# A graph network's third edge stage: one of each slot's 16 gathered tiles made by one-hot matrix products

## What was changed

Tile 4 of each of the 192 full slots is no longer gathered. The whole table is loaded into SBUF once (98 rows to a partition) and split into three bf16 parts whose sum is the float32 value. For each slot, VectorE takes the tile's 128 source numbers, divided by 7, as keys; TensorE spreads them over the partitions with one product by the identity; VectorE compares them with 14 rows of numbers into 14 one-hot matrices (128 x 1792, bf16); TensorE multiplies these by the three parts of the table, 42 products of 224 columns that add up in PSUM; and VectorE picks, of the seven rows found, the right one by a mask and a sum. For slot n's turn the key is made three slots ahead, the one-hots and the products two, and the pick one, each on VectorE before the run sums of the present slot. TensorE's first PSUM stage uses one bank where it alternated between two; the second bank holds the keys and the products. The diff, without the parts that move two groups of semaphores to the builder:

```diff
@@ -63,6 +63,8 @@
 ROW_AT2, ROW_AT3, ROW_SLOT3 = 12, 8, 1
 ROW_REGS = 32
 SP_ROWS, ACT_ROWS = (1, 3), (2, 4)
+HN, HB2 = 14, 7
+HOT3 = 4
 BY_ROW = (1, 2, 3, 4)
 LANES = 2
 NTAB = 2
...
@@ -1801,13 +1802,31 @@
         idx_ready, turned, turned_c, pre, pre_r, mid, mid_r, fin, zready, run_ready, vsteps = (
             sem(s) for s in ("idx_ready3e", "turned3", "turned_c3", "pre", "pre_r", "mid", "mid_r", "fin", "zready",
                              "run_ready3", "vsteps3"))
+        ysb, y_rest = sb("ysb", [P, NB * MSG]), sb("y_rest", [P, NB * MSG])
+        parts_y = [sb(f"y_part{i}", [P, NB * MSG], BF16) for i in range(3)]
+        seq_i, place_i = sb("seq3_i", [P, HB2], I32), sb("place3_i", [P, HN], I32)
+        seq, place = sb("seq3", [P, HB2]), sb("place3", [P, HN])
+        hot_src, hot_key, hot_in = (sb(f"hot3_{s}", [P, NS3 * CHUNKS3]) for s in ("src", "key", "in"))
+        key, mask = sb("key3", [P, 1]), sb("mask3", [P, HB2])
+        hot, picked = sb("hot3", [P, HN, P], BF16), sb("picked3", [P, HB2, MSG])
+        y_loaded, seqs_made, keyed, key_spread, hot_ready, y_found, y_picked, parts_done = (
+            sem(s) for s in ("y_loaded3", "seqs_made3", "keyed3", "key_spread3", "hot_ready3", "y_found3", "y_picked3",
+                             "parts_done3"))
+        psK, psP = k.ps[:, 1, 0:P], k.ps[:, 1, 2 * P:2 * P + HB2 * MSG]
         e32 = ins["edge_attr_32"].rearrange("(p t) f -> p (t f)", p=P)
         Z = k.Z[0:E, :].rearrange("(p t) f -> p (t f)", p=P)
         R3 = k.R3[0:E, :].rearrange("(p t) f -> p t f", p=P)
         LAST = CHUNKS3 - 1
 
         def ps(stage, q):
-            return k.ps[:, LANES * stage + q % LANES, 0:W]
+            return k.ps[:, LANES * stage + (q % LANES if stage else 0), 0:W]
+
+        def after(c, q, m):
+
+            return c + (q + m) // NS3, (q + m) % NS3
+
+        def within(c, q):
+            return not (isinstance(c, int) and c >= CHUNKS3)
 
         def groups(steps):
 
@@ -1838,6 +1857,7 @@
                 fetch_rows(nc, sp, lists[:, :], yg[:, ROW_SLOT3, ROW_AT3 * MSG:(ROW_AT3 + 1) * MSG], ytab, 4 * MSG, by_row)
                 list_rows(c + 1)
 
+            sp.dma_start(ysb[:, :], k.ytab.rearrange("(p b) f -> p (b f)", p=P)).then_inc(y_loaded, 16)
             list_rows(0)
             row_tile(0)
             with sp.Fori(0, LAST) as c:
@@ -1855,13 +1875,16 @@
 
         @block.gpsimd
         def _(pool):
+            pool.iota(seq_i[:, :], pattern=[[1, HB2]], base=0, channel_multiplier=0).then_inc(seqs_made, 1)
+            pool.iota(place_i[:, :], pattern=[[1, HN]], base=0, channel_multiplier=HN).then_inc(seqs_made, 1)
+
             def slot(c, q, steps):
                 hold(pool, idx_ready, NS3 * c + q + 1, k.passed)
                 if not is_first(c):
 
                     hold(pool, pre, NS3 * c + q + 1 - NS3, k.passed)
                 for t in range(steps):
-                    if by_rows(c, q) and t == ROW_AT3:
+                    if within(c, q) and t == HOT3 or by_rows(c, q) and t == ROW_AT3:
                         continue
                     gather(pool, yg[:, q, t * MSG:(t + 1) * MSG], k.ytab, idx[:, q, t:t + 1], got[q])
 
@@ -1879,8 +1902,8 @@
                 n, m = NS3 * c + q, q % LANES
                 behind = lags(c, q, LANES)
                 pe.wait_ge(loaded[q], 32 * c + 32)
-                if behind:
-                    pe.wait_ge(turned_c, n + 1 - LANES)
+                if lags(c, q, 1):
+                    pe.wait_ge(turned_c, n)
                 for a, w in groups(steps):
                     last = nc.tensor.transpose(ps(0, q)[0:w, a:a + P], ea[:, q, a:a + w], k.ident[:, :])
                 last.then_inc(turned, 1)
@@ -1895,7 +1918,9 @@
                         if by_rows(c, q):
                             pe.wait_ge(by_row, 16 * P)
                             pe.sem_clear(by_row)
-                        pe.wait_ge(got[q], 16 * (SL3 - (q == ROW_SLOT3)) * c + 16 * (steps - by_rows(c, q)))
+                        if within(c, q):
+                            pe.wait_ge(y_picked, n + 1)
+                        pe.wait_ge(got[q], 16 * (SL3 - 1 - (q == ROW_SLOT3)) * c + 16 * (steps - within(c, q) - by_rows(c, q)))
                     for g, _ in groups(steps):
                         if a <= g < b:
                             nc.tensor.matmul(ps(1, q)[0:w, g:g + P], zx[:, q, g:g + w], k.ident[:, :],
@@ -1918,11 +1943,36 @@
                                             start=True, stop=True)
                 last.then_inc(fin, 1)
 
+            def spread_key(c, q):
+                pe.wait_ge(keyed, NS3 * c + q + 1)
+                nc.tensor.matmul(psK, key[:, 0:1].to_broadcast([P, P]), k.ident[:, :], start=True, stop=True)\
+                    .then_inc(key_spread, 1)
+
+            def find(c, q):
+                pe.wait_ge(hot_ready, NS3 * c + q + 1)
+                for i in range(HN):
+                    for part in parts_y:
+                        last = nc.tensor.matmul(psP, hot[:, i, :], part[:, i * HB2 * MSG:(i + 1) * HB2 * MSG],
+                                                start=i == 0 and part is parts_y[0], stop=i == HN - 1 and part is parts_y[2])
+                last.then_inc(y_found, 1)
+
             def body(c):
                 for q in range(NS3):
                     slot(c, q, SL3)
-
-            turns(pe, CHUNKS3, body)
+                    for work, m in ((spread_key, 3), (find, 2)):
+                        if within(*after(c, q, m)):
+                            work(*after(c, q, m))
+
+            spread_key(0, 0)
+            pe.wait_ge(parts_done, 1)
+            find(0, 0)
+            spread_key(0, 1)
+            spread_key(0, 2)
+            find(0, 1)
+            body(0)
+            with pe.Fori(1, LAST) as c:
+                body(c)
+            body(LAST)
             for q, steps in enumerate(TAILS3):
                 slot(CHUNKS3, q, steps)
 
@@ -2029,10 +2079,52 @@
                     else:
                         b.then_inc(run_ready, 1)
 
+            def next_key(c, q):
+                copy_at(v, key[:, :], hot_key[:, bass.ds(NS3 * c + q, 1)]).then_inc(keyed, 1)
+
+            def one_hots(c, q):
+                v.wait_ge(key_spread, NS3 * c + q + 1)
+                v.tensor_tensor(hot[:, :, :], over(psK, 1, HN), over(place[:, :], 2, P), ALU.is_equal).then_inc(hot_ready, 1)
+
+            def pick(c, q):
+                s.done(v.tensor_tensor(mask[:, :], seq[:, :], hot_in[:, bass.ds(NS3 * c + q, 1)].to_broadcast([P, HB2]), ALU.is_equal))
+                v.wait_ge(y_found, NS3 * c + q + 1)
+                s.wait(s.n)
+                s.link(v.tensor_tensor(picked[:, :, :], psP.rearrange("p (b f) -> p b f", f=MSG), over(mask[:, :], 2, MSG), ALU.mult))
+                v.tensor_reduce(yg[:, q, HOT3 * MSG:(HOT3 + 1) * MSG], picked[:, :, :].rearrange("p b f -> p f b"), AX.X, ALU.add)\
+                    .then_inc(y_picked, 1)
+
+            def prepare():
+                s.done(v.tensor_copy(hot_src[:, :], k.src_i[:, 0:CHUNKS3 * CH3].rearrange("p (n t) -> p n t", t=SL3)[:, :, HOT3]))
+                v.wait_ge(seqs_made, 2)
+                s.done(v.tensor_copy(seq[:, :], seq_i[:, :]))
+                s.done(v.tensor_copy(place[:, :], place_i[:, :]))
+                s.wait(s.n)
+                s.link(v.tensor_scalar(hot_key[:, :], hot_src[:, :], 1.0 / HB2, -3.0 / HB2, ALU.mult, ALU.add))
+                s.link(v.tensor_scalar(hot_key[:, :], hot_key[:, :], 1.5 * 2.0 ** 23, None, ALU.add))
+                s.link(v.tensor_scalar(hot_key[:, :], hot_key[:, :], -1.5 * 2.0 ** 23, None, ALU.add))
+                next_key(0, 0)
+                s.done(v.scalar_tensor_tensor(out=hot_in[:, :], in0=hot_key[:, :], scalar=-1.0 * HB2, in1=hot_src[:, :],
+                                              op0=ALU.mult, op1=ALU.add))
+                v.wait_ge(y_loaded, 16)
+                s.link(v.tensor_copy(parts_y[0][:, :], ysb[:, :]))
+                s.link(v.tensor_tensor(y_rest[:, :], ysb[:, :], parts_y[0][:, :], ALU.subtract))
+                s.link(v.tensor_copy(parts_y[1][:, :], y_rest[:, :]))
+                v.tensor_tensor(parts_y[2][:, :], y_rest[:, :], parts_y[1][:, :], ALU.subtract).then_inc(parts_done, 1)
+                v.wait_ge(parts_done, 1)
+                one_hots(0, 0)
+                pick(0, 0)
+                next_key(0, 1)
+                one_hots(0, 1)
+                next_key(0, 2)
+
             def body(c):
                 s.fresh()
                 for q in range(NS3):
                     spread_z(c + (q + 1) // NS3, (q + 1) % NS3, SL3)
+                    for work, m in ((pick, 1), (one_hots, 2), (next_key, 3)):
+                        if within(*after(c, q, m)):
+                            work(*after(c, q, m))
                     aggregate(c, q, SL3)
                     v.wait_ge(run_ready, NS3 * c + q + 1)
                     meta(c + 1, q)
@@ -2041,7 +2133,11 @@
                 meta(0, q)
             s.wait(s.n)
```

(13 more changed lines are left out.)

## The computation

```python
row, col = (edge_index[0], edge_index[1])          # src, dst; x is [12500, 64]
m = jnp.concatenate([x[row], x[col], edge_attr], axis=1)
h = jnp.maximum(m @ W1 + b1, 0.0)                  # MSG = 32 columns
h = jnp.maximum(h @ W2 + b2, 0.0)
h = h @ W3 + b3
s = jax.ops.segment_sum(h, col, num_segments=n)
agg_max = jax.ops.segment_max(h, col, num_segments=n)
```

## Baseline

| | before |
|---|---|
| time, median of 3 runs | 12749.02 us (12747.56 to 12751.22) |
| the profiled execution, time | 12744.54 us |
| its span | 12742.7 us |
| Pool busy | 9537.5 us, 75% of the span |
| VectorE busy | 6179.3 us, 48% |
| TensorE matmuls busy | 2970.5 us, 23% |
| ScalarE busy | 1252.9 us, 10% |

### One profiled run, no edit

How to read it: one execution, slowest core, us unless ns; L and a number is a source line. 1 busy time by engine, 2 the same in 40 slices (tenths; PEclk the granted TensorE clock), 3 DMA queues, 4 the chain that set the end, 5 groups by cost and what they waited for, 6 DMA issues and landing times. The chain is left out here.

```text
span 12742.7 us, 117881 instructions
## 1 busy us (share of the span) xinstructions
PE 2970.5 (23%) x12074; PEld 2055.6 (16%) x12074; DVE 6179.3 (48%) x21579; ACT 1252.9 (10%) x3613; POOL 9537.5 (75%) x9956
## 2 busy tenths in 40 slices
PE   2000011111100640000000000013545545545455
PEld 2000011111100320000000000012333333333334
DVE  8877477777743432222222222224555555555555
ACT  3111111111111330000000000000101001011001
POOL 7777777777777767777777777777777777777776
PEclk6555555555555775555555555555555555555556
DMA  6444444444444432222222222222222222222221
GB/s 168 120 118 116 115 127 117 118 116 118 116 119 115 127 120 74 66 66 74 66 70 66 66 66 72 68 52 55 68 67 67 67 68 67 67 67 67 67 67 49
DMA packets 766546, 1107.81 MB, mean 87 GB/s; under 512 B 277264, under 2 KB 383263, under 8 KB 765038
## 3 DMA queue, kind: packets, MB, share of 16 engines
q0 software_dynamic: 328208, 302.76, 12.8%
q1 hardware_dynamic: 257781, 569.91, 12.3%
q10 hardware_dynamic: 179944, 229.99, 6.1%
HBM read 548.77 MB, written 553.01 MB: 86 GB/s over the span
## 5 line engine op out<-in xcount | busy, mean ns | idle before, releaser
L137 POOL DMA_INDIRECT g<-in_edge_attr,idxs x3072 | 2955.4, 962 | 938.3 <-issue 857.1
L137 POOL DMA_INDIRECT yg<-ytab,idx x3077 | 2911.6, 946 | 949.4 <-issue 920.1
L137 POOL DMA_INDIRECT msg<-Y,idx x3025 | 2874.0, 950 | 984.8 <-issue 923.5
L1600 DVE SCALAR_TENSOR_TENSOR run<-run,same,msg 128x64 f32<-128x64 f32 x3125 | 891.0, 285 | 2910.9 <-DMA msg<-Y,idx 2803.4
L611 DVE SCALAR_TENSOR_TENSOR run<-run,sameD 128x80 f32<-128x80 f32 x3072 | 907.9, 296 | 1324.3 <-DMA g<-in_edge_attr,idxs 882.5
L2023 DVE SCALAR_TENSOR_TENSOR run<-run,same,ps 128x32 f32<-128x32 f32 x3125 | 774.7, 248 | 1584.1 <-PE ps L1917 1428.7
L1156 PE MATMUL ps<-tail,before 128*128 128x64 f32 (+2 forms) x10 | 2.8, 421 | 4456.5 <-PEq L1470 3811.3
L1901 PE MATMUL ps<-ident,zx 128*128 128x128 f32 x1564 | 524.8, 439 | 1460.6 <-DMA yg<-ytab,idx 1430.5
L2006 DVE SCALAR_TENSOR_TENSOR zx<-zx,same,zs 128x32 f32<-128x32 f32 x3124 | 793.4, 254 | 135.3 <-DVE anew L1989 28.6
L615 DVE SCALAR_TENSOR_TENSOR runS<-runS,sameS,g 128x64 f32<-128x64 f32 x3072 | 852.4, 277 | 0.1
L1000 PE MATMUL ps<-hot 128*98 128x128 bf16 x3072 | 373.1, 315 | 1816.3 <-DVE hot L718 1816.3
(11 more groups left out here) (356 smaller groups left out, 5893.0 us busy)
## 6 DMA issues: line engine op xcount, KB each, us to landing
R<-run SPq DMA_DIRECT2D x390, 320.0 KB, 2.3
msg<-Y ACTq DMA_DIRECT2D x6400, 0.2 KB
msg<-Y SPq DMA_DIRECT2D x6400, 0.2 KB
R<-run SPq DMA_DIRECT2D x195, 512.0 KB, 3.0
R<-run SPq DMA_DIRECT2D x124, 800.0 KB, 5.3
v<-in_edge_attr ACTq DMA_DIRECT2D x384, 256.0 KB
yg<-ytab SPq DMA_DIRECT2D x6144, 0.1 KB
RA<-runS SPq DMA_DIRECT2D x256, 256.0 KB, 2.9
```

The source lines that it names most:

```text
L137: eng.indirect_dma_start(out=out, out_offset=None, in_=table, in_offset=bass.IndirectOffsetOnAxis(ap=index, axis=0)).then_inc(sem, 16)
L1600: ins_ = v.scalar_tensor_tensor(out=run[:, q, t, :], in0=prev, scalar=same[:, q, t:t + 1], in1=msg[:, q, t, :], op0=ALU.mult, op1=ALU.add)
```

## Forecast, written ahead of the run

Pool's back-to-back gathers were taken to bound the third edge stage; 192 fewer at 1.255 us save 241 us, less some 17 us for late TensorE slots, giving 12,525 us; range 12,500 to 12,680.

## Measured

Faster: a run takes 1.8% less time than it did.

The changed kernel takes 12518.07 us (median of 4 runs, 12515.74 to 12519.05), beside 12750.12 us for the kernel before in the same comparison (4 runs): a ratio of 0.9818, 95% interval 0.9801 to 0.9835. That is 232 us or 1.8% less; the forecast was 12,525 us.

The account below looks back on a forecast made before the run.

Parts of the forecast that it names:

- One gather less in 192 slots is worth 241 us while Pool is the bound: Third edge stage: dropping 192 Pool gathers at 1.255 us each saves 241 us, 19.8 to 18.5 us a slot.
- VectorE has room: Third edge stage, each slot: compare about 2.0 us, four small operations under 2 us, within 7.71 us idle before run sums.
- TensorE is tight, but a dense run of 42 products lifts its clock, so that Pool sets the pace again: Third edge stage: TensorE needs 22.7 us a slot at the low clock, 18.3 with only the products at twice the rate.
- Some 17 us are lost to slots in which TensorE is late: Third edge stage: of the 241 us saved, some 17 us go to slots where TensorE is late.
- The load and split of the table at the start hide behind four slots gathered ahead: Start of the third edge stage: loading and splitting the table hides behind four slots gathered ahead; no loss allowed for.
- The other side: Third edge stage: clock stays low, TensorE sets 22.7 us a slot, 560 us more, about 13,310 us; chance of slower 0.18.

## Looking back

### Why the prediction was right, and where two terms were not

The main cause: GpSimd's issuing of gathers sets the pace of the third edge stage, before and after, and the change issues 192 fewer. At 1.2514 us each that is 240 us; 8.3 us are given back at the stage's start; 232 us were measured. With all of the new work kept and the 192 gathers issued again into a spare buffer, the kernel took 8.7 us more than the kernel before and its stage 8.0 us more; with the gathers left out and the new work of each slot left out too, the kernel took 235 us less.

- *One gather less in 192 slots is worth 241 us while Pool is the bound.* Right: 2,638 gathers were issued in the same 3,300 us in either kernel.
- *VectorE has room.* Right: its five new operations take 2.014 us (the compare) and 0.392, 0.535, 0.158 and 0.143 us, 3.2 us in all where about 2.0 for the compare and under 2 for the rest were forecast, and it still idles 3.2 us a slot before the run sums.
- *TensorE is tight, but a dense run of 42 products lifts its clock, so that Pool sets the pace again.* Right, and with more room than was reckoned. The forecast was that a slot needs 22.7 us at the lower level, above Pool's 18.5, and 18.3 with the products alone at the full clock. It needed 18.5 less the 2.7 that TensorE waits for gathers, 15.8 us on average, because the clock stays up behind the products: of the turns of the edge features a matmul fell from a mean of 395 to 273 ns, of the first layer from 1049 to 637, and a run of 42 products took 5.0 us on average. The granted clock of the stage rose from 0.56 to 0.78, and with the products left out it was 0.57. The Trainium skill ("TensorE: Matmul & The Clock Gate", Part 1) says that the gate sets the rate by how busy TensorE has recently been; the trace agrees, and goes on agreeing where the products were made twice over: 0.93, at no cost in the stage's time.
- *Some 17 us are lost to slots in which TensorE is late.* Wrong term: nothing measurable was lost there. With 0, 42 or 84 products a slot Pool issued 2,643, 2,638 and 2,637 gathers in the same 3,300 us (the first in an execution whose median gather was 3 ns shorter).
- *The load and split of the table at the start hide behind four slots gathered ahead.* Wrong: this was the 8.3 us. Pool did not have to wait for the result, since behind the split its gathers run on unbroken; but VectorE's split held up Pool itself, in three gathers of 2.34, 4.98 and 3.86 us where 0.95 is usual. With one cast left of the split's four operations one gather of 2.13 us was left, and the stage was 6.9 us shorter than one with the whole split at the same pace.
- *The forecast came within 7 us of the time partly by luck:* it allowed 17 us for a loss that did not occur and nothing for one of 8.3 us that did, and the two partly cancel.
- *The other side, about 13,310 us with a clock that stays low,* did not come about. What the change would cost at the lower level throughout was not tried.

### What to carry to other kernels

Where one engine issues work at a fixed pace, take the gain as the number of issues removed times its pace, and test it by issuing them again with nobody reading the result. For work moved to TensorE, read its slack at the clock that it will have under the new load: here dense products made the matmuls right behind them cheaper as well. Ask of one-time preparation not only whether its result is ready in time, but whether it stops the engine that sets the pace.

### What the runs showed of the hardware

A gather that Pool issues, indices in SBUF, does not finish beside some VectorE operations. Beside a cast of 128x3136 from SBUF to SBUF (1.79 us, ended at 8736.93) it took 2.34 us and ended 0.11 us after it. One begun 0.39 us into a subtraction of two SBUF operands (3.42 us) ended only 0.12 us after the cast that came next: 4.98 us. One beside a subtraction alone (3.43 us, ended at 8745.67) took 3.86 us and ended 0.82 us after it. Beside the compare that reads PSUM (2.02 us), gathers took their usual 0.95 us.

In these runs, how long after the operation the gather ended went by when it began, not by the kind of operation. The gather that ended 0.11 us after the cast had begun 0.44 us before it. In the kernel with one cast left, the gather began 0.51 us into the cast (1.82 us, ended at 8713.88) and ended 0.82 us after it, as the one beside the subtraction alone did. The one of 4.98 us had 0.04 us between the end of the subtraction and the start of the next cast, and ended only after that.

The Trainium skill ("SBUF — State Buffer", Who interferes with whom) has VectorE and GpSimd share one pair of SBUF ports, locked for a whole instruction, by copies and casts in a two-port mode and, against GpSimd instructions that read SBUF, by operations with two SBUF inputs; the trace agrees for both kinds, in that each of these gathers ended only after the operation that it ran into (1.79 to 3.43 us).
